# Keys of a context attention made for two slabs at a time by seven half-size products

### What does this kernel compute?

```python
# key_tokens: the context (8, 2048, 512); query_tokens: layer norm of x (8, 128, 512)
k = jnp.einsum('bkt,hta->bhka', key_tokens, key_down)          # H, T, A = 8, 512, 64
q = jnp.einsum('bqt,hta->bhqa', query_tokens, query_down) + query_down_bias[None]
logits = jnp.einsum('bhka,bhqa->bhkq', k, q)
m = jnp.max(logits, axis=-2, keepdims=True)
xe = logits * jnp.exp(logits - m)
attn = xe / (jnp.sum(jnp.abs(xe), axis=-2, keepdims=True) + 1.0)
vs = jnp.einsum('bhkq,bkt->bhqt', attn, key_tokens)             # the attended product
vs = jnp.einsum('bhqc,hct->bhqt', jnp.einsum('bhqt,htc->bhqc', vs, value_down), value_up)
return vs.sum(axis=1)
```

### What was edited?

From the third slab on, the keys of two slabs (u and u + 1) and one chunk are computed together as a 2x2 block product: blocks of the two slabs' key weights against blocks of the transposed context, with seven products instead of eight, each 128 x 256 with a sum over 256. Pair q has its products 1, 2, 3 in step 2q + 3 and 6, 7, 5, 4 in step 2q + 4. On TensorE they stand between the thirds of the attended product. ScalarE evicts products 1 and 3, VectorE the others, by additions into the key tiles. GpSimd forms the weight sums at the start and, for each pair, turns the chunk of the transposed context into its block differences in place, after product 3. For that each chunk of the transposed context is loaded once a pair, into three slots of the stream instead of four resident ones; the fourth holds weight sums and two temporaries. There are six key tiles instead of two; the value weights of a slab and the query weights share one tile, which is loaded in turns; and the query product of the next batch comes three steps later.

```diff
-    KEYS, SLOTS, EXPS = 2, 7, 2
+    KEYS, SLOTS, EXPS, CHUNKS = 6, 7, 2, 3
+    HALF = CH // 2
+    PLAIN = 2 * NCH
+    PAIRED = (NU - 2) // 2 * NCH
...
-        w_query = s.sb("w_query", [P, DC, H * A])
         q_bias = s.sb("q_bias", [P, DC])
-        down = s.sb("down", [P, HG, DC, C])
-        up = s.sb("up", [P, HG, D])
+        slab = s.sb("slab", [P, DC, H * A])
+        w_query = slab
+        down = slab[:, 0:2].rearrange("p k n -> p (k n)").rearrange("p (r m c) -> p r m c", r=HG, c=C)
+        up = slab[:, 2:4]
         context = s.sb("context", [P, NCH, DC, D])
         sides = s.sb("sides", [P, NCH, 3, 2, D // 2])
         context_t = ahead.stream
+        spare = ahead.stream[:, CHUNKS].rearrange("p k n -> p (k n)")
+        w_sums = spare[:, 0:6 * HALF].rearrange("p (h s k m) -> p h s k m", h=2, s=3, m=P)
+        first_product, second_sum = spare[:, 6 * HALF:7 * HALF], spare[:, 7 * HALF:8 * HALF]
...
+        def key_steps(n, what):
+
+            q, second = divmod(n - 3, 2)
+            return [("product", q, i) for i in what[second]] if 0 <= q < PAIRED else []
+
+        def pair_of(q):
+
+            return 2 * (q // NCH + 1), q % NCH
+
+        def key_ready(n):
+
+            u, c = divmod(n, NCH)
+            return ("key", u, c) if n < PLAIN else ("product", (u // 2 - 1) * NCH + c, 4 if u % 2 else 5)
+
+        key_slot, key_before = {}, {}
+        free = [(k, None) for k in range(KEYS)]
+        for n in range(-1, NU * NCH):
+            if n >= 0:
+                free.append((key_slot[n], n))
+            made = [n + 1] * (n + 1 < PLAIN)
+            if n % 2 and 0 <= (n - 3) // 2 < PAIRED:
+                u, c = pair_of((n - 3) // 2)
+                made += [u * NCH + c, (u + 1) * NCH + c]
+            for m in made:
+                key_slot[m], key_before[m] = free.pop(0)
...
+        def key_weight(i, h, k):
+            if i in (5, 6, 3):
+                return w_sums[:, h, (5, 6, 3).index(i), k, :]
+            col = (2 * h + (i in (4, 7))) * P
+            return w_key[:, k + 2 * (i in (2, 4)), col:col + P]
+
+        def key_moving(i, slot, k):
+            return context_t[:, slot, k + 2 * (i in (2, 3, 4, 6)), HALF * (i in (3, 6, 7)):HALF * (i in (3, 6, 7)) + HALF]
...
             b, g = divmod(u, NG)
-            out = [("score", u, c)] * (u < NU) + [("key", *divmod(n + 1, NCH))] * (n + 1 < NU * NCH)
-            out += [("sums", u - 2)] * (c == 2 and u >= 2)
-            out += [("attend", (n - LAG) // NCH, (n - LAG) % NCH)] * (0 <= n - LAG < NU * NCH)
+            products = key_steps(n, ((1, 2, 3), (6, 7, 5, 4)))
+            parts = [("attend", (n - LAG) // NCH, (n - LAG) % NCH, part) for part in range(3)] * (0 <= n - LAG < NU * NCH)
+            out = [("score", u, c)] * (u < NU) + [("key", *divmod(n + 1, NCH))] * (n + 1 < PLAIN)
+            now = 1 + n % 2
+            out += products[:now] + [("sums", u - 2)] * (c == 2 and u >= 2) + parts[:1] + products[now:now + 1] + parts[1:2]
+            out += products[now + 1:now + 2] + parts[2:] + products[now + 2:]
...
+            return out + [("hidden", b + 1)] * (g == 2 and c == 1 and b + 1 < B) + [("query", b + 1)] * (g == 3 and c == 0 and b + 1 < B)
...
+            products = key_steps(n, ((1, 3), ()))
+            out += products[:1] + [("exp", *late)] * is_late + products[1:] + [("abs", *late)] * is_late
...
+            products = key_steps(n, ((2,), (6, 7, 5, 4)))
+            out = [("shift", *late)] * is_late
+            out = products[:1] + out if c == 1 else out + products[:1]
+            out += [("max", u, c)] * (u < NU and c > 0) + [("fold", u)] * (u < NU and c == NCH - 1)
+            out += [("sums", u - 2)] * (c == 2 and u >= 2) + products[1:2] + [("weigh", *late)] * is_late + products[2:]
...
+            out += key_steps(n, (("sides",), ())) + [("weights", 0, 0)] * (n == PLAIN)
...
+                def load_use(j):
+                    if j >= len(chunk_uses):
+                        return
+                    what, u, c = chunk_uses[j]
+                    if what == "product":
+                        u, c = pair_of(u)
+                    if j >= CHUNKS:
+                        what, v, d = last = chunk_uses[j - CHUNKS]
+                        if what == "product":
+                            last = ("product", v, 4)
+                        sp.wait_ge(ring.full_of(last), ring.count(last))
+                    sp.dma_start(context_t[:, j % CHUNKS], ctx_t_dram[u // NG * NCH + c]
+                                 .rearrange("(t p) k -> p t k", p=P)).then_inc(ctx_t_landed[j % CHUNKS], 16)
...
+                    elif what == "product":
+
+                        pool.wait_ge(full_a, ring.count(("product", u, 3)))
+                        chunk = context_t[:, use_no[("product", u, 1)] % CHUNKS]
+                        b11, b12, b21, b22 = chunk[:, 0:2, 0:HALF], chunk[:, 0:2, HALF:], chunk[:, 2:4, 0:HALF], chunk[:, 2:4, HALF:]
+                        link(nc.gpsimd.tensor_tensor(b11, b12, b11, ALU.subtract))
+                        link(nc.gpsimd.tensor_tensor(b12, b22, b12, ALU.subtract))
+                        link(nc.gpsimd.tensor_tensor(b22, b22, b11, ALU.subtract))
+                        nc.gpsimd.tensor_tensor(b21, b22, b21, ALU.subtract).then_inc(key_sides, 1)
...
+                    elif what == "product":
+                        act.wait_ge(full_a, ring.count(t))
+                        if t[2] == 1:
+                            if u:
+                                act.wait_ge(out_d, ring.count(("product", u - 1, 6)))
+                            nc.scalar.copy(first_product, ring.bank(t)[:, 0:HALF]).then_inc(out_a, 1)
+                        else:
+                            v, c = pair_of(u)
+                            if key_before[v * NCH + c] is not None:
+                                act.wait_ge(scored, key_before[v * NCH + c] + 1)
+                            nc.scalar.copy(keys_t[:, key_slot[v * NCH + c], HALF:], ring.bank(t)[:, 0:HALF]).then_inc(out_a, 1)
...
+                    elif what == "product":
+                        v, c = pair_of(u)
+                        upper, lower = v * NCH + c, (v + 1) * NCH + c
+                        c11, c12 = keys_t[:, key_slot[upper], 0:HALF], keys_t[:, key_slot[upper], HALF:]
+                        c21, c22 = keys_t[:, key_slot[lower], 0:HALF], keys_t[:, key_slot[lower], HALF:]
+                        p = ring.bank(t)[:, 0:HALF]
+                        dve.wait_ge(full_d, ring.count(t))
+                        if t[2] == 2:
+                            dve.wait_ge(out_a, ring.count(("product", u, 1)))
+                            if key_before[upper] is not None:
+                                dve.wait_ge(scored, key_before[upper] + 1)
+                            last = nc.vector.tensor_tensor(c11, first_product, p, ALU.add)
+                        elif t[2] == 6:
+                            last = nc.vector.tensor_tensor(second_sum, first_product, p, ALU.add)
+                        elif t[2] == 7:
+                            dve.wait_ge(out_d, ring.count(("product", u, 6)))
+                            if key_before[lower] is not None:
+                                dve.wait_ge(scored, key_before[lower] + 1)
+                            last = nc.vector.tensor_tensor(c21, second_sum, p, ALU.add)
+                        elif t[2] == 5:
+                            dve.wait_ge(out_d, ring.count(("product", u, 7)))
+                            dve.wait_ge(out_a, ring.count(("product", u, 3)))
+                            link(nc.vector.tensor_tensor(c12, c12, second_sum, ALU.add))
+                            nc.vector.tensor_tensor(c22, c21, p, ALU.add)
+                            last = nc.vector.tensor_tensor(c12, c12, p, ALU.add)
+                        else:
+                            dve.wait_ge(out_d, ring.count(("product", u, 5)))
+                            last = nc.vector.tensor_tensor(c21, c21, p, ALU.subtract)
+                        last.then_inc(out_d, 1)
...
-                        for i, (left, right) in enumerate(PRODUCTS):
+                        for i in ((0, 1), (2, 3), (4, 5, 6))[t[3]]:
+                            left, right = PRODUCTS[i]
...
+                    elif what == "product":
+                        i, j = t[2], use_no[("product", u, 1)]
+                        h = pair_of(u)[0] // 2 % 2
+                        pe.wait_ge(ctx_t_landed[j % CHUNKS], 16 * (j // CHUNKS + 1))
+                        pe.wait_ge(w_loaded["key"], 16)
+                        if h == 0 or i == 3:
+                            pe.wait_ge(key_sides, sides_count[("weights", h, 0)])
+                        if i >= 4:
+                            pe.wait_ge(key_sides, sides_count[("product", u, "sides")])
+                        for k in range(2):
+                            last = nc.tensor.matmul(bank_t[:, 0:HALF], key_weight(i, h, k), key_moving(i, j % CHUNKS, k),
```

(95 more changed lines are left out.)

8 lines of the change are left out of this document (2 added, 6 removed).

### What does the profiler show before the change?

How to read it: one execution, slowest core, us unless ns; L and a number is a source line. 1 busy time by engine, 2 the same in 40 slices (tenths; PEclk the granted TensorE clock), 3 DMA queues, 4 the chain that set the end, 5 groups by cost and what they waited for, 6 DMA issues and landing times. The chain is left out here.

```text
span 3713.2 us, 72728 instructions
## 1 busy us (share of the span) xinstructions
PE 3604.4 (97%) x30558; PEld 2679.4 (72%) x30558; DVE 2293.4 (62%) x3553; ACT 1505.0 (41%) x2669; POOL 1380.9 (37%) x1113
## 2 busy tenths in 40 slices
PE   8999999999999999989999999999999999999997
PEld 5878787787778787867756656666666666667785
DVE  5675766666665757646555432566666666666557
ACT  2232323232323323224423312366665666565444
POOL 3252524233342525212221220265565655562322
PEclk9999999999999999999999999999999999999999
DMA  4222222222212222220040275222112112201000
GB/s 151 72 70 60 72 72 72 60 72 60 72 40 80 60 73 71 83 86 24 24 142 24 89 248 184 83 72 69 40 59 67 57 40 72 64 10 58 13 1 24
DMA packets 156753, 258.97 MB, mean 70 GB/s; under 512 B 20944, under 2 KB 63568, under 8 KB 154640
## 3 DMA queue, kind: packets, MB, share of 16 engines
q1 hardware_dynamic: 121872, 188.15, 15.8%
q0 software_dynamic: 13104, 47.98, 3.7%
q10 hardware_dynamic: 21456, 18.20, 2.3%
HBM read 221.16 MB, written 33.13 MB: 68 GB/s over the span
## 5 line engine op out<-in xcount | busy, mean ns | idle before, releaser
L1605 POOL TENSOR_TENSOR context_partial<-context_partial,context_weights_t 128x512 f32<-128x512 f32 x300 | 381.6, 1272 | 309.9 <-ACT context_weights_t L1635 293.3
L635 PE MATMUL swishmax_bank<-ahead_stream,ahead_w 128*128 128x512 f32 x1024 | 475.9, 608 | 11.2 <-DMA ahead_stream<-in_context_t_dram 7.3
L1819 PE MATMUL context_bank<-ahead_stream,ahead_staged 128*128 128x512 f32 x1024 | 475.6, 607 | 3.0 <-PEq L1181 1.7
L467 ACT COPY swishmax_raw<-swishmax_score 128x1024 f32<-128x1024 f32 x128 | 129.5, 1012 | 616.2 <-PE swishmax_score L606 608.3
L447 POOL TENSOR_TENSOR swishmax_partial_sum<-swishmax_partial_sum,swishmax_exps 128x512 f32<-128x512 f32 x96 | 123.7, 1289 | 649.4 <-ACT swishmax_exps L473 649.1
L635 PEld LDWEIGHTS swishmax_bank<-ahead_stream,ahead_w 128*128 128x128 f32 x1024 | 185.0, 190 | 212.0 <-issue 192.2
L1819 PEld LDWEIGHTS context_bank<-ahead_stream,ahead_staged 128*128 128x128 f32 x1024 | 184.9, 190 | 203.9 <-issue 187.6
L1828 PEld LDWEIGHTS context_bank<-ahead_w,ahead_stream 128*128 128x128 f32 x2304 | 275.7, 192 | 54.7 <-issue 54.2
L1635 ACT ACTIVATE context_weights_t<-context_weights_t 128x1024 f32<-128x1024 f32 x256 | 270.1, 1055 | 102.4 <-DVE context_weights_t L1719 100.6
L1719 DVE TENSOR_TENSOR context_weights_t<-context_weights_t,context_spread 128x1024 f32<-128x1024 f32 x256 | 300.9, 1215 | 11.7 <-ACT context_spread L1630 8.0
L1696 DVE TENSOR_TENSOR context_highest<-context_highest,context_score 128x512 f32<-128x512 f32 x192 | 132.1, 688 | 263.8 <-ACT context_weights_t L1624 263.0
(11 more groups left out here) (386 smaller groups left out, 6549.1 us busy)
## 6 DMA issues: line engine op xcount, KB each, us to landing
ahead_stream<-in_context_t_dram SPq DMA_DIRECT2D x78, 1024.0 KB, 6.9
swishmax_context<-in_context_dram POOLq DMA_DIRECT2D x32, 1024.0 KB, 5.8
swishmax_down<-_L_xattn_value_down_dram SPq DMA_DIRECT2D x64, 256.0 KB, 3.4
swishmax_up<-in_L_xattn_value_up_dram SPq DMA_DIRECT2D x32, 512.0 KB, 6.7
ahead_values<-ahead_staged SPq DMA_DIRECT2D x14, 1024.0 KB, 9.1
context_values<-ahead_values SPq DMA_DIRECT2D x56, 256.0 KB, 3.2
experts_w<-in_L_ffn_W_dram SPq DMA_DIRECT2D x16, 512.0 KB, 12.5
context_shift<-context_minima ACTq DMA_DIRECT2D x32, 256.0 KB, 3.4
```

Source lines behind the costliest of these rows:

```text
L635: last = nc.tensor.matmul(bank_t[:], w_key[:, k, g * P:(g + 1) * P], context_t[:, c, k, :], start=k == 0, stop=k == DC - 1)
L1605: link(nc.gpsimd.tensor_tensor(acc, acc, w_t[:, :, k, :], ALU.add))
L1819: last = nc.tensor.matmul(bank_t[:], w["k"][:, k, g * P:(g + 1) * P], context_t[:, c, k, :], start=k == 0, stop=k == DC - 1)
```

### What were the times without the change?

| | |
|---|---|
| time, median of 3 runs | 3713.48 us (3711.48 to 3714.34) |
| profiled execution | 3714.96 us, span 3713.2 us |
| TensorE matmul busy over the span | 3604.4 us, 97% |
| VectorE busy | 2293.4 us, 62% |
| ScalarE busy | 1505.0 us, 41% |
| GpSimd busy | 1380.9 us, 37% |
| granted clock, mean | 0.992 |

### What did the forecast say?

TensorE was taken to bound the stage, busy for 1,471.7 of its first 1,490 us. Against 47 us gained stood 93 us lost (30 slabs at 3.1 us), giving likeliest 3,760 us, range 3,690 to 3,822 us.

### Did it help?

Run time went up by 5.2%.

The changed kernel takes 3906.48 us (3901.35 to 3912.4, 4 runs) against 3713.91 us: ratio 1.0519, interval 1.05 to 1.0537, 193 us slower. The forecast was 3,760 us with an upper bound of 3,822 us.

The account below looks back on a forecast made before the run.

Parts of the forecast that it names:

- The direction and its mechanism: Key stage: VectorE's additions and GpSimd's subtractions delay the third chunk, costing more than seven products save; slower by over 0.2%: 0.66.
- The saving of 47 us: TensorE's keys: seven products take 6.10 us instead of 6.88, 0.78 us less for each of 60 pairs, 47 us.
- The stop in the third chunk: TensorE waits in a slab's third chunk for product five's bank, 2 to 4 us; 30 slabs at 3.1 us, 93 us.
- the forecast's chain: VectorE: second chunk's weighting from 5.7 to 12.1 us, TensorE's chunk 10 us, values 2.3, about 13 us to the bank's release.
- The rival: VectorE and GpSimd overlap less, stops stay at 0.7 us a slab, 21 us, time 3,687 us; faster by over 0.2%: 0.27.

### Why the prediction missed the size

A slab is two heads of one batch, gone through in four chunks of 512 context rows; four slabs make a batch.

**The direction and its mechanism were right.** The prediction said that VectorE and GpSimd would cost more than the seven products save, in each slab's third chunk. That chunk went from 13.19 to 17.86 us. Over a batch the four third chunks cost 20.4 us, its sixth chunk 5.2 us and its first chunks 2.7 us; the others gave back 6.5 us, so that a batch got 21.7 us longer.

**The main cause** of the 193 us is GpSimd's four in-place differences of the context chunk for each pair. Without them the kernel took 3794.4 us, 112 us less. With equal work on GpSimd that no product waits for it took 3908.8 us, so the differences cost mainly through VectorE, whose two-input operations on SBUF are stretched beside them from 0.42 to 1.4 us. That ends the second chunk's weighting late; values, maximum, sums, weighting and product five's additions follow without a gap, and the attended and the inner product wait for them. Of the 14.2 us that a batch got shorter without the differences, the third chunks are 6.4 and the sixth chunk 6.0. VectorE's additions by themselves cost less: 53 us where the differences are left out (3794.4 us with them at full width, 3741.5 at one column), 34 us beside the differences (3906.5 against 3872.6 us). The other 28 us stay with both cut down (3741.5 against 3713.9 us).

**The saving of 47 us** was sized rightly where it could show: chunks with three products got 0.84 us shorter and those with four 0.02 us longer, 1.64 us in a slab against 1.56 us forecast. The wrong step is that all of it would count against VectorE's and GpSimd's costs. With the differences left out and the additions one column wide the kernel took 3741.5 us, 25 us above the kernel before as run beside it (3716.7 us) and 75 us above the 3,667 us that the saving promised. About 42 us of that is in the third chunks (a batch takes 197.6 us instead of 190.6, for six batches). There 4.0 us of keys and sums (640.62 to 644.59) had stood between a chunk's scores and the next slab's first attended product; one product and the sums, 1.6 us (625.53 to 627.09), do now, and TensorE waits. Most of the rest is at the start, where loads into three slots, plain keys and the first pairs meet; what waits for what there was not taken apart.

**The stop in the third chunk** is the term of the sum that was mis-sized. It was put at 2 to 4 us and entered at 3.1, 93 us in 30 slabs. The four third chunks of a batch grew by 20.4 us, 5.1 each: 60 us more over 30 slabs. The links of the forecast's chain held: the second chunk's weighting began 5.8 us into the chunk and ended at 12.7 (5.7 and 12.1 forecast), the chunk took 10.1 us (10), the values 2.3 (2.3), and from the end of the weighting to the bank's release VectorE took 13.3 us (13). Read that way the forecast releases the bank 15.1 us into the third chunk (12.1 - 10 + 13), where the inner product had begun at 11.3 us before (639.52 to 650.84): a stop of 3.8 us. It began at 15.9 us. So the chain came to more than was entered, and nothing in the forecast gives a reason for the smaller figure.

**Stops elsewhere** were not in the sum. The sixth chunk of each batch went from 10.98 to 16.13 us: GpSimd's context sums stretch the weighting ahead of it, and TensorE waits 2.97 us for product five's bank. It takes the differences as well to make this stop: without them that chunk took 10.16 us, with the context sums as they were. The start of the stage gave 44.5 us (220.5 against 176.0 us to the seventeenth chunk), 12 of them moved work. This start holds the first slabs' third chunks, so it overlaps with the 60 us above, and the two must not be added.

**The clock** was not in the sum either. After the 2.97 us stop of the sixth chunk the next groups ran at half rate, 3.57 us instead of 1.83 for eight product instructions and 3.00 instead of 1.78 for the sixteen behind them: 3.0 us in each such chunk. The mean clock over the first 1,490 us fell from 1.00 to 0.97; if all of that were on the path it would be about 45 us (0.03 x 1,490), an upper estimate, as part of it falls where TensorE would have waited anyway. The Trainium skill says in "TensorE: Matmul & The Clock Gate", Part 1, that a monitor gates the array's clock by how busy it has been; the trace agrees, as the low stretch stands right behind a stop.

**The rival**, that VectorE and GpSimd overlap less than before, the stops stay at 0.7 us a slab and the time is 3,687 us, fell at its condition: the overlap was not less but more. The first three small operations of a weighting, 0.60 to 0.61 us on average before, took 0.97 to 1.03 us. Before, some of them were stretched beside GpSimd's context sums and its tally. The GpSimd row shown for that kernel, at 631.34 us, had ended when the stretched operation at 633.72 began; the one beside it is this:

```profile
632.68 2.14 POOL L434 TENSOR_TENSOR swishmax_sides<-swishmax_context,swishmax_sides 128x512 f32<-128x512 f32 x1
```

**Which chunk gets the work** mattered little in the one shift tried, and the order on VectorE matters some: with the pairs one step earlier the kernel took 3901.4 us, the wait having moved from the third to the fourth chunk; with product five's additions ahead of the weighting it took 3866.7 us.

### What carries over to other kernels?

A product saved on a busy engine is worth its time only if the sums that pay for it fit beside what the other engines do in the same chunk; count VectorE's operations at the length they have beside GpSimd, not alone (here 1.4 us instead of 0.42). Work taken out from between a producer's end and its next use (here keys ahead of the attended product) was also cover for a chain elsewhere; with it gone TensorE waited for that chain even where most of the added work was left out. A stop on TensorE can cost as much again by the clock: 3.0 us behind one of 2.97 us.

### What did the runs show of the hardware?

An operation of VectorE with one operand in PSUM kept its 0.42 us beside GpSimd, while one of the same size with both in SBUF took 1.37 to 1.49 us. In the changed kernel the second and the fourth of these lines are VectorE's, the fourth with an operand (the attended product) in PSUM:

```profile
634.28 1.33 POOL L530 TENSOR_TENSOR ahead_stream<-ahead_stream 128x512 f32<-128x512 f32 x1
634.52 1.37 DVE L644 TENSOR_TENSOR swishmax_weights_x<-swishmax_weights_x,swishmax_raw 128x256 f32<-128x256 f32 x1
635.58 1.45 POOL L540 TENSOR_TENSOR swishmax_partial_sum<-swishmax_exps 128x512 f32<-128x512 f32 x1
635.82 0.41 DVE L650 TENSOR_TENSOR swishmax_partial<-swishmax_pair,swishmax_attended 128x256 f32<-128x256 f32 x1
```

That agrees with the Trainium skill, "GPSIMD Engine Reference", section Specifications, which names GpSimd's SBUF interfaces as shared with VectorE and puts the contention on VectorE's instructions with two SBUF inputs or in a mode that uses two ports. The four stretched operations of the weighting at 630.29 to 635.89 us each end 0.3 us after the difference beside them ends (at 631.38, 632.79, 634.20 and 635.61 us). The first of these differences took 2.28 us beside a wide VectorE operation of 1.23 us, and the other three 1.33 us: GpSimd is held up too.

Even an addition one column wide took 1.22 us when it fell beside GpSimd's tally, against 0.15 us with an operand in PSUM, and it ended as the tally did (637.02 and 637.00 us):

```profile
635.80 1.22 DVE L694 TENSOR_TENSOR swishmax_keys_t<-swishmax_keys_t,ahead_stream 128x1 f32<-128x1 f32 x1
637.06 0.15 DVE L695 TENSOR_TENSOR swishmax_keys_t<-swishmax_keys_t,swishmax_bank 128x1 f32<-128x1 f32 x1
...
635.68 1.32 POOL L540 TENSOR_TENSOR swishmax_partial_sum<-swishmax_partial_sum,swishmax_exps 128x512 f32<-128x512 f32 x1
```

So at both widths tried, 1 and 256 columns, what is paid is the wait for the neighbour's instruction.
